# Product keys: for the second tile of a pair the eight heads are summed on TensorE alone

## The chip, the cores and the metric

One core of a Trainium2 chip runs the whole program in one launch. The metric is the device time of one execution in microseconds (us); the figure for the kernel before is the median of three runs. An engine runs its own queue of instructions in order and meets the others only at semaphores.

## The reference

Two layers act on x of shape (2, 2048, 256), each of the form x + attention(norm(x)) + ffn(norm(x)). The first layer's "ffn" is the product-key part, and it alone is touched:

```python
s0 = einsum('bshq,kq->bshk', q0, k0)       # 8 heads, 32 keys, cosine scores
s1 = einsum('bshq,kq->bshk', q1, k1)
ts0, ti0 = top_k(s0, 4); ts1, ti1 = top_k(s1, 4)
comb_s = ts0[..., :, None] + ts1[..., None, :]    # 16 pairs, all kept
comb_i = ti0[..., :, None] * 32 + ti1[..., None, :]
w   = softmax(comb_s)
eh  = gelu(einsum('bshkd,bsd->bshk', expert_down[idx], hidden))
out = einsum('bshko,bshk->bso', expert_up[idx], eh * w)
```

There are 256 experts and indices above 255 are taken as 255. Since the softmax of a sum of two scores is a product of two softmaxes, each head's weights over 256 experts are an outer product of 8 rows by 32 columns, plus a correction at expert 255. The weights of the eight heads are summed, multiplied by the gelu of x times all experts' down vectors, and applied to the up vectors.

## The kernel before

The program is a sequence of stages, each in its own block: `norm_first`, `ssm`, `product_keys`, `norm_project`, `attention`, `attention_out`, `moe`. No engine begins the next block before all have left the one before. `product_keys` handles the 4096 tokens as 32 tiles of 128 tokens, two tiles making a pair (16 pairs, k = 0 to 15), and two pairs making a block of 512 tokens. `rounds` unrolls four steps in a loop; the last four steps (pairs 12 to 15) are written out as `final`, without the work for later blocks.

What each engine does in the step of a pair, in its own order:

- **TensorE** (`step`, L788): in an odd pair `norms` of a coming block; in an even pair `pieces`, four query chunks of a coming block (L759), two of them each waiting until ScalarE has emptied the bank (`piece_out`, L835); then `scores` (L784) for the pair three ahead; then L800, the sums of the heads: for each of the two tiles and each half e of the 256 experts it multiplies `prod` of one head by the identity and accumulates in PSUM (`pT`), so that the result is both summed over heads and turned. It waits for `prod_ok` before each tile. Then `turn_norms` (odd), L809 (the output, waits for `gw_ok`) and, in an even pair, two more `pieces` of the down projection.
- **ScalarE**: `gates` (L853, gelu), `exps` (L864), `raw` (L860, scores out of PSUM), `queries` (L835, L840), `roots` (L846).
- **GpSimd** (`step`, L901): `scale` (L896) for the next pair; then for each tile L911, the outer product into `prod` (128 x 2048, after `a0_ok` and after `summed` has freed the buffer of the pair before), L916, which adds heads 4 to 7 onto heads 0 to 3, and L920, one column for the clipped expert, which signals `prod_ok`.
- **VectorE** (`step`, L1017): for the next pair `best` (L958, MAX8), every second time `inverse`, `onto_res` of the pair before (L1015), `mark` (L970), `mask` (L977), `sums`, `shares` (ending in L997 and L1001, which signals `a0_ok`); then `leave` of this pair (L1010), which waits for both tiles of L800 and signals `gw_ok`.

The order is fixed by the program text of each queue. `prod`, `a0`, `ex` and the raw scores have two buffers each (for `prod` one per tile of the pair).

Of the kernel before, what the change touches and what calls it, by code (L numbers as in the profile page):

```python
# [16 lines left out]
ALU = mybir.AluOpType  # L17
# [17 lines left out]
PK_HEADS, QD, NKEY, TOPK_DIM = 8, 64, 32, 4  # L35
# [651 lines left out]
def product_keys(nc, sem, res, normT, ident, weights, stats):  # L687
# [6 lines left out]
    SCORES = SETS * NKEY  # L694
    PAIRS = TILES // 2
    PIECES = QCH + DC
    with ExitStack() as c:
        def sb(name, shape, dt=F32):
            return c.enter_context(nc.sbuf_tensor("pk_" + name, shape, dt))
# [14 lines left out]
        prod = sb("prod", [P, 2, PK_HEADS, PK_EXP])  # L714
# [28 lines left out]
        with nc.Block() as block:  # L743
            @block.tensor
            def _(pe):

                pe.nop().then_inc(piece_out, 2)
                pe.nop().then_inc(root_ok, 1)
                pe.nop().then_inc(inv_ok, 1)
                pe.nop().then_inc(s_ok, 1)  # L750
                pe.nop().then_inc(gw_ok, 1)
                pe.nop().then_inc(o_left, 1)

                def pieces(b, which):
                    for x in which:
                        w, at = (weights.wq, x) if x < QCH else (weights.down, x - QCH)
                        pe.wait_ge(piece_out, b * PIECES + x + 1)
                        for d in range(DC):
                            last = nc.tensor.matmul(pQ[:, x % 2, :], w[:, d, at * P:(at + 1) * P], normT[:, d, bass.ds(b * BLK, BLK)],  # L759
                                                    start=d == 0, stop=d == DC - 1)  # L760
                        last.then_inc(piece, 1)

                def norms(b):

                    pe.wait_ge(sq_ok, b + 1)
                    pe.wait_ge(root_ok, b + 1)
                    for m in range(QCH):
                        last = nc.tensor.matmul(pN[32 * m:32 * (m + 1), :], weights.halves[:], qs[:, m, :], start=True, stop=True,
                                                tile_position=(0, 32 * m))
                    last.then_inc(n2_ok, 1)  # L770

                def turn_norms(b):
                    pe.wait_ge(root_ok, b + 2)
                    pe.wait_ge(inv_ok, b * 2 + 1)
                    for t in range(SUB):
                        last = nc.tensor.transpose(pI[:, t * P:(t + 1) * P], nrm[:, t * P:(t + 1) * P], ident[:])
                    last.then_inc(norm_turned, 1)

                def scores(k, b, h, p):
                    pe.wait_ge(piece_out, b * PIECES + QCH + 2)  # L780
                    pe.wait_ge(s_ok, k + 1)
                    for t in range(2):
                        for m in range(QCH):
                            last = nc.tensor.matmul(pS[:, t, m * P:(m + 1) * P], qn[:, h, m, (p * 2 + t) * P:(p * 2 + t + 1) * P],  # L784
                                                    weights.keys[:], start=True, stop=True)
                    last.then_inc(sc_ok, 1)

                def step(n, b, i, final):  # L788
                    if i % 2 and not final:
                        norms(b + 2 + i // 2)  # L790
                    if i % 2 == 0 and not final:
                        pieces(b + 2 + i // 2, range(QCH))
                    if not (final and i >= 1):
                        scores(n + 3, b + (i + 3) // 2, (i + 3) // 2 % 2, (i + 3) % 2)
                    pe.wait_ge(gw_ok, n + 1)
                    for t in range(2):
                        pe.wait_ge(prod_ok, n * 2 + t + 1)
                        for e in range(DC):
                            for x in range(PK_HEADS // 2):
                                last = nc.tensor.matmul(turned[:, e, t * P:(t + 1) * P], prod[:, t, x, e * P:(e + 1) * P], ident[:],  # L800
                                                        start=x == 0, stop=x == PK_HEADS // 2 - 1)
                        last.then_inc(summed, 1)
                    if i % 2 and not final:
                        turn_norms(b + 2 + i // 2)
                    pe.wait_ge(gw_ok, n + 2)
                    pe.wait_ge(o_left, n + 1)
                    for t in range(2):
                        for e in range(DC):
                            last = nc.tensor.matmul(pO[:, t * D:(t + 1) * D], gw[:, e, t * P:(t + 1) * P], weights.upw[:, e, :],  # L809
                                                    start=e == 0, stop=e == DC - 1)  # L810
                    last.then_inc(o_ok, 1)
                    if i % 2 == 0 and not final:
                        pieces(b + 2 + i // 2, range(QCH, PIECES))

                for b in range(2):
                    pieces(b, range(QCH))
                    norms(b)
                    turn_norms(b)
                    if b == 0:
                        for k in range(2):  # L820
                            scores(k, 0, 0, k)
                    else:
                        scores(2, 1, 1, 0)
                    pieces(b, range(QCH, PIECES))
                rounds(pe, step)

            @block.scalar
            def _(act):
                def queries(b, h):
# [3 lines left out]
                    for m in range(QCH):  # L833
                        act.wait_ge(piece, b * PIECES + m + 1)
                        nc.scalar.activation(qn[:, h, m, :], pQ[:, m % 2, :], ACT.Identity, scale=stats.gain[:],  # L835
# [52 lines left out]
            @block.gpsimd  # L888
            def _(pool):

                def scale(k, b, h, slot):
                    pool.wait_ge(s_ok, k + 2)
                    pool.wait_ge(inv_ok, b * 2 + 3)
                    if not isinstance(k, int) or k > 1:
                        pool.wait_ge(prod_ok, k * 2 - 2)
                    nc.gpsimd.tensor_tensor(ex[:, slot].rearrange("p t (a k) -> p (t a) k", k=NKEY),  # L896
                                            s_[:, slot].rearrange("p t (a k) -> p (t a) k", k=NKEY),
                                            inv[:, h, slot * 2 * SETS:(slot + 1) * 2 * SETS].unsqueeze(2).broadcast_to((P, 2 * SETS, NKEY)),
                                            ALU.mult).then_inc(scaled, 1)

                def step(k, b, i, final):  # L901
                        slot = i % 2
                        if not (final and i == 3):
                            scale(k + 1, b + (i + 1) // 2, (i + 1) // 2 % 2, (i + 1) % 2)
                        pool.wait_ge(a0_ok, k + 1)
                        for t in range(2):
                            pool.wait_ge(summed, k * 2 + t + 1)
                            first = a0[:, slot, t].unsqueeze(3)
                            second = ex[:, slot, t].rearrange("p (h f b) -> p h f b", h=PK_HEADS, f=2)[:, :, 1:2, :]
                            shape = (P, PK_HEADS, ROWS_IN, NKEY)  # L910
                            nc.gpsimd.tensor_tensor(prod[:, t].rearrange("p h (a b) -> p h a b", a=ROWS_IN),  # L911
                                                    first.broadcast_to(shape), second.broadcast_to(shape), ALU.mult).then_inc(multiplied, 1)

                            pool.wait_ge(last_ok, k + 1)
                            pool.wait_ge(multiplied, (k * 2 + t) * 2 + 1)
                            nc.gpsimd.tensor_tensor(prod[:, t, 0:PK_HEADS // 2], prod[:, t, 0:PK_HEADS // 2],  # L916
                                                    prod[:, t, PK_HEADS // 2:], ALU.add).then_inc(multiplied, 1)
                            pool.wait_ge(multiplied, (k * 2 + t) * 2 + 2)
                            clipped = prod[:, t, 0, PK_EXP - 1:]
                            nc.gpsimd.tensor_tensor(clipped, clipped, last_w[:, slot, t], ALU.add).then_inc(prod_ok, 1)  # L920

                scale(0, 0, 0, 0)
                rounds(pool, step)

            @block.vector
# [1321 lines left out]
```

## Time and profile before

| what | value |
|---|---|
| median of three runs | 2096.83 us (2096.05 to 2097.67) |
| the profiled execution, its own time | 2097.07 us |
| its span in the trace | 2095.3 us |
| mean granted TensorE clock | 0.925 of full |
| busy in the whole span | TensorE 86%, VectorE 68%, ScalarE 45%, GpSimd 27% |
| `product_keys` in the trace | about 384 to 681 us |
| L916 | 32 instructions, 79.7 us busy |
| L800 | 512 matmul records, 75.3 us busy |

An fp32 matmul leaves two records in the trace, so 512 records of L800 are 256 matmuls: 16 pairs, 2 tiles, 2 halves, 4 heads. In the timelines neighbouring instructions of one kind are merged: "x16" is then a count of records. Ends of matmuls are modelled, so a row of them can reach a little over the start of the next.

### The profile page before, as it was taken

What the parts mean: (1) busy time and instruction counts of PE and PEld (TensorE: products, weight loads), DVE (VectorE), ACT (ScalarE), POOL (GpSimd) and SP (SyncE); (2) the same over time, 40 slices, a digit from 0 to 9 for tenths busy, and PEclk for the clock granted to TensorE, in tenths of its full rate; (3) what the DMA queues carried; (4) which work ended last, traced back from release to release, by engine and by line L of the source; (5) the groups of instructions that cost most, each with busy time, mean ns of one, the idle gap of its engine ahead of it and who ended that gap; (6) DMA issues with size and microseconds to landing.
All of it is one profiled execution on the core that took longest, in us unless ns stands there. A gap on an engine that the chain in (4) does not pass through costs nothing. (4 is left out here: it accounts for less than half of the span.)

```text
span 2095.3 us, 32464 instructions
## 1 busy us (share of the span) xinstructions
PE 1796.3 (86%) x10219; PEld 916.0 (44%) x10306; DVE 1422.4 (68%) x3931; ACT 952.2 (45%) x1278; POOL 570.9 (27%) x454
## 2 busy tenths in 40 slices
PE   4999998788875784488999999899999998899997
PEld 4444555466564452122322222222222226678776
DVE  7458886589895887488888888788888842211121
ACT  4014332534340564255766776577656673121211
POOL 4000000388887565400101010101010012222221
PEclk7899999899997896688999999999999999999999
DMA  4200000000000367220303030403021006232320
GB/s 151 102 0 1 0 0 0 1 1 0 1 0 0 128 181 185 79 47 1 72 1 72 2 73 1 62 13 72 2 54 19 1 1 252 70 124 80 128 74 12
DMA packets 66749, 108.15 MB, mean 52 GB/s; under 512 B 15480, under 2 KB 50430, under 8 KB 64048
## 3 DMA queue, kind: packets, MB, share of 16 engines
q1 hardware_dynamic: 61232, 95.12, 16.7%
q0 software_dynamic: 5376, 11.27, 1.6%
q8 instruction: 74, 1.21, 0.3%
q14 instruction: 67, 0.55, 0.1%
HBM read 69.49 MB, written 40.18 MB: 52 GB/s over the span
## 5 line engine op out<-in xcount | busy, mean ns | idle before, releaser
L1862 DVE TENSOR_REDUCE at_peak<-at_pM 128x1 f32<-128x512 f32 (+3 forms) x1152 | 705.4, 657 | 144.8 <-PE at_pM L1723 82.3
L1821 ACT ACTIVATE at_prob<-at_pS 128x1024 f32<-128x1024 f32 (+3 forms) x640 | 541.5, 895 | 291.2 <-PE at_pS L1756 168.5
L1771 PE MATMUL at_pO<-at_prob,op_v 128*17 128x512 f32 (+3 forms) x2560 | 298.7, 539 | 29.9 <-POOL at_prob L1682 28.7
L1756 PE MATMUL at_pS<-op_q,op_k 97*128 97x512 bf16 (+7 forms) x1193 | 309.7, 362 | 9.2 <-ACT at_prob L1821 2.5
L1723 PE MATMUL at_pM<-op_k,op_q 64*128 64x512 bf16 (+3 forms) x1280 | 235.3, 373 | 69.3 <-DVE at_peak L1862 52.2
L1682 POOL TENSOR_SCALAR_AFFINE_SELECT at_prob<-at_prob 128x512 f32<-128x512 f32 x128 | 81.5, 637 | 773.0 <-ACT at_prob L1821 772.7
L1723 PEld LDWEIGHTS at_pM<-op_k,op_q 64*128 64x128 bf16 x1280 | 65.0, 94 | 390.2 <-DVE at_peak L1862 340.3
L1756 PEld LDWEIGHTS at_pS<-op_q,op_k 97*128 97x128 bf16 (+1 forms) x1280 | 95.0, 99 | 141.6 <-ACT at_prob L1821 59.5
L2070 PE MATMUL me_pH<-me_xT,ex_w 128*128 128x320 f32 x512 | 141.1, 437 | 0.6 <-DVE me_xT L2119 0.6
L2080 PE MATMUL me_pO<-ex_w,me_h 128*128 128x256 f32 x640 | 139.7, 379 | 0.6 <-ACT me_h L2101 0.6
L2080 PEld LDWEIGHTS me_pO<-ex_w,me_h 128*128 128x128 f32 x640 | 120.9, 190 | 17.4 <-ACT me_h L2101 1.1
L896 POOL TENSOR_TENSOR pk_ex<-pk_s,pk_inv 128x1024 f32<-128x1024 f32 x16 | 30.6, 1914 | 342.8 <-ACT pk_s L860 340.7
L911 POOL TENSOR_TENSOR pk_prod<-pk_a,pk_ex 128x2048 f32<-128x2048 f32 x32 | 116.4, 3638 | 24.3 <-DVE pk_a L1001 18.5
L2070 PEld LDWEIGHTS me_pH<-me_xT,ex_w 128*128 128x128 f32 x512 | 98.3, 192 | 41.4 <-issue 2.4
L800 PE MATMUL pk_pT<-ident,pk_prod 128*128 128x128 f32 x512 | 75.3, 312 | 36.5 <-POOL pk_prod L920 36.5
L2101 ACT ACTIVATE me_h<-me_pH,me_b1e 128x320 f32<-128x320 f32 x128 | 67.5, 527 | 78.8 <-PE me_pH L2070 78.8
L2132 DVE TENSOR_TENSOR me_eo<-me_pO,ex_b 128x256 f32<-128x256 f32 x40 | 17.0, 425 | 122.3 <-PE me_pO L2080 122.3
L2119 DVE COPY me_xT<-me_pX 128x256 f32<-128x256 f32 x40 | 15.5, 419 | 122.5 <-PE me_pX L2058 122.5
L800 PEld LDWEIGHTS pk_pT<-ident,pk_prod 128*128 128x128 f32 x512 | 71.3, 224 | 39.9 <-POOL pk_prod L920 30.7
L1771 PEld LDWEIGHTS at_pO<-at_prob,op_v 128*17 128x17 f32 x2560 | 42.5, 95 | 100.6 <-issue 72.3
L970 DVE MATCH_REPLACE8 pk_rep<-pk_top,pk_s 128x32 f32<-128x32 f32 x512 | 82.6, 177 | 0.0
L2164 POOL DMA_INDIRECT out<-me_eo,me_at x40 | 39.9, 998 | 152.8 <-DVE me_eo L2135 152.8
(242 smaller groups left out, 2542.8 us busy)
## 6 DMA issues: line engine op xcount, KB each, us to landing
ex_w<-in_w SPq DMA_DIRECT2D x16, 1024.0 KB, 8.2
split_rows<-pj_parts SPq DMA_DIRECT2D x32, 384.0 KB, 3.9
op_q<-split_rows SPq DMA_DIRECT2D x96, 128.0 KB, 3.7
op_k<-split_rows SPq DMA_DIRECT2D x96, 128.0 KB, 3.9
moe_in<-ss_empty SPq DMA_DIRECT2D x20, 258.0 KB, 4.4
ex_xe<-moe_in SPq DMA_DIRECT2D x8, 645.0 KB, 4.3
v_padded<-pj_vp SPq DMA_DIRECT2D x32, 136.0 KB, 3.2
op_v<-v_padded SPq DMA_DIRECT2D x8, 544.0 KB, 3.6
```

The costliest lines, as they stand in the source:

```text
L800: last = nc.tensor.matmul(turned[:, e, t * P:(t + 1) * P], prod[:, t, x, e * P:(e + 1) * P], ident[:], start=x == 0, stop=x == PK_HEADS // ...
L911: nc.gpsimd.tensor_tensor(prod[:, t].rearrange("p h (a b) -> p h a b", a=ROWS_IN), first.broadcast_to(shape), second.broadcast_to(shape), ...
L970: last = nc.vector.match_replace(self.rep3[:, a, :], top[:, a, :], self.s3[:, a, :], -1000.0)
L1682: nc.gpsimd.affine_select(block, block, [[0, HPG], [1, P]], ALU.is_ge, zero, base=0, channel_multiplier=-1).then_inc(cut, 1)
L1723: last = nc.tensor.matmul(to[odd], q[s][at, odd, r, i * P:(i + 1) * P], k[s][at, odd, r, ch * BLK:ch * BLK + width], start=True, stop=ch < ...
L1756: last = nc.tensor.matmul(pS[:, pair, odd, r * P:], k[s][0:ROWS_OF[odd], odd, pair, kt * P:(kt + 1) * P], q[s][0:ROWS_OF[odd], odd, pair, ...
L1771: last = nc.tensor.matmul(pO[32 * h:32 * h + VCOLS, r * P:], v[s][:, kt, h * VCOLS:(h + 1) * VCOLS], prob[:, step % RING, h, r * P:], star ...
L1821: nc.scalar.activation(prob[:, step % RING, pair * 2:pair * 2 + 2, r * P:], pS[:, pair, :, r * P:], ACT.Exp, scale=HD ** -0.5).then_inc(p_ ...
L1862: nc.vector.tensor_reduce(peak[:, pairs[0]:pairs[-1] + 1, odd, qs, ch], pM[:, bank, 0:len(pairs) * width].rearrange("p (r k) -> p r k", r= ...
L2070: last = nc.tensor.matmul(pH[:, n % 4, 0:HC], w1[s][:, d, f * P:(f + 1) * P], xT[s][:, d, k * HC:(k + 1) * HC], start=d == 0, stop=d == DC ...
L2080: last = nc.tensor.matmul(pO[:, t % 2, 0:D], h[:, f, t * P:(t + 1) * P], w2[s][:, f, :], start=f == 0, stop=f == FC - 1)
L2101: nc.scalar.activation(h[:, n // 2, (n % 2) * HC:(n % 2 + 1) * HC], pH[:, n % 4, 0:HC], ACT.Relu, bias=b1e[:, n // 2:n // 2 + 1]).then_inc ...
```

## The change

For the first tile of each pair nothing is different. For the second tile GpSimd no longer runs L916, and TensorE's L800 sums eight heads in place of four. The counts of the semaphore `multiplied`, on which GpSimd waits for itself, follow the missing increment.

```diff
+    HEADS_LEFT = (PK_HEADS // 2, PK_HEADS)
...
                     for t in range(2):
                         pe.wait_ge(prod_ok, n * 2 + t + 1)
                         for e in range(DC):
-                            for x in range(PK_HEADS // 2):
+                            for x in range(HEADS_LEFT[t]):
                                 last = nc.tensor.matmul(turned[:, e, t * P:(t + 1) * P], prod[:, t, x, e * P:(e + 1) * P], ident[:],
-                                                        start=x == 0, stop=x == PK_HEADS // 2 - 1)
+                                                        start=x == 0, stop=x == HEADS_LEFT[t] - 1)
                         last.then_inc(summed, 1)
...
                             pool.wait_ge(last_ok, k + 1)
-                            pool.wait_ge(multiplied, (k * 2 + t) * 2 + 1)
-                            nc.gpsimd.tensor_tensor(prod[:, t, 0:PK_HEADS // 2], prod[:, t, 0:PK_HEADS // 2],
-                                                    prod[:, t, PK_HEADS // 2:], ALU.add).then_inc(multiplied, 1)
-                            pool.wait_ge(multiplied, (k * 2 + t) * 2 + 2)
+                            pool.wait_ge(multiplied, k * 3 + t * 2 + 1)
+                            if HEADS_LEFT[t] < PK_HEADS:
+                                nc.gpsimd.tensor_tensor(prod[:, t, 0:PK_HEADS // 2], prod[:, t, 0:PK_HEADS // 2],
+                                                        prod[:, t, PK_HEADS // 2:], ALU.add).then_inc(multiplied, 1)
+                                pool.wait_ge(multiplied, k * 3 + 2)
                             clipped = prod[:, t, 0, PK_EXP - 1:]
                             nc.gpsimd.tensor_tensor(clipped, clipped, last_w[:, slot, t], ALU.add).then_inc(prod_ok, 1)
```

## Rows read from the trace of the kernel before

**Rows 1.** Table by stretches: from:to, length, busy us (instructions) of each engine, granted clock.

```profile
core 0: us, PE busy (x) PEld busy (x) DVE busy (x) ACT busy (x) POOL busy (x), PEclk, DMA share, GB/s
425.40:609.77 184.37, 156.82 (x814) 110.52 (x815) 172.11 (x1198) 72.52 (x77) 164.09 (x78) 0.95 0.00 1
```

**Rows 2.** Timeline of VectorE, L1010: start, length, instruction, idle time before.

```profile
425.40 0.69 DVE L1010 TENSOR_TENSOR pk_gw<-pk_g,pk_pT 128x512 f32<-128x512 f32 x1 [4.90 <-PE pk_pT L800]
440.20 0.68 DVE L1010 TENSOR_TENSOR pk_gw<-pk_g,pk_pT 128x512 f32<-128x512 f32 x1
...
473.17 0.67 DVE L1010 TENSOR_TENSOR pk_gw<-pk_g,pk_pT 128x512 f32<-128x512 f32 x1
490.05 0.69 DVE L1010 TENSOR_TENSOR pk_gw<-pk_g,pk_pT 128x512 f32<-128x512 f32 x1
507.45 0.69 DVE L1010 TENSOR_TENSOR pk_gw<-pk_g,pk_pT 128x512 f32<-128x512 f32 x1 [0.80 <-PE pk_pT L800]
...
609.77 0.69 DVE L1010 TENSOR_TENSOR pk_gw<-pk_g,pk_pT 128x512 f32<-128x512 f32 x1 [0.55 <-PE pk_pT L800]
626.05 0.68 DVE L1010 TENSOR_TENSOR pk_gw<-pk_g,pk_pT 128x512 f32<-128x512 f32 x1
643.63 0.69 DVE L1010 TENSOR_TENSOR pk_gw<-pk_g,pk_pT 128x512 f32<-128x512 f32 x1 [1.36 <-PE pk_pT L800]
...
675.61 0.69 DVE L1010 TENSOR_TENSOR pk_gw<-pk_g,pk_pT 128x512 f32<-128x512 f32 x1 [10.59 <-PE pk_pT L800]
```

**Rows 3.** Timeline of VectorE, the mask L977, L1001 and one L958.

```profile
394.50 1.23 DVE L977 SCALAR_TENSOR_TENSOR pk_ex<-pk_rep,pk_ex 128x1024 f32<-128x1024 f32 x1
...
398.47 0.28 DVE L1001 TENSOR_TENSOR pk_a<-pk_ex,pk_share 128x128 f32<-128x128 f32 x1
...
483.73 3.14 DVE L977 SCALAR_TENSOR_TENSOR pk_ex<-pk_rep,pk_ex 128x1024 f32<-128x1024 f32 x1
...
489.85 0.28 DVE L1001 TENSOR_TENSOR pk_a<-pk_ex,pk_share 128x128 f32<-128x128 f32 x1
...
499.87 1.43 DVE L977 SCALAR_TENSOR_TENSOR pk_ex<-pk_rep,pk_ex 128x1024 f32<-128x1024 f32 x1
...
544.11 3.07 DVE L958 MAX8 pk_top<-pk_s 128x8 f32<-128x32 f32 x32 [2.44 <-issue]
```

**Rows 4.** Timeline of GpSimd around pairs 3 to 5, and one row of pair 15.

```profile
483.44 2.36 POOL L916 TENSOR_TENSOR pk_prod<-pk_prod 128x1024 f32<-128x1024 f32 x1
485.88 1.05 POOL L920 TENSOR_TENSOR pk_prod<-pk_prod,pk_last_w 128x1 f32<-128x1 f32 x1
...
490.29 3.64 POOL L911 TENSOR_TENSOR pk_prod<-pk_a,pk_ex 128x2048 f32<-128x2048 f32 x1 [1.37 <-DVE pk_a L1001]
...
496.58 3.64 POOL L911 TENSOR_TENSOR pk_prod<-pk_a,pk_ex 128x2048 f32<-128x2048 f32 x1
...
503.58 0.19 POOL L920 TENSOR_TENSOR pk_prod<-pk_prod,pk_last_w 128x1 f32<-128x1 f32 x1
503.85 1.91 POOL L896 TENSOR_TENSOR pk_ex<-pk_s,pk_inv 128x1024 f32<-128x1024 f32 x1
...
659.01 3.63 POOL L911 TENSOR_TENSOR pk_prod<-pk_a,pk_ex 128x2048 f32<-128x2048 f32 x1 [3.06 <-DVE pk_a L1001]
```

**Rows 5.** Timeline of TensorE, the sums L800 of five pairs.

```profile
434.39 1.95 PE L800 MATMUL pk_pT<-ident,pk_prod 128*128 128x128 f32 x16
...
485.64 3.74 PE L800 MATMUL pk_pT<-ident,pk_prod 128*128 128x128 f32 x32
...
619.83 1.95 PE L800 MATMUL pk_pT<-ident,pk_prod 128*128 128x128 f32 x16
...
639.81 3.79 PE L800 MATMUL pk_pT<-ident,pk_prod 128*128 128x128 f32 x16 [3.88 <-POOL pk_prod L920]
...
671.79 3.78 PE L800 MATMUL pk_pT<-ident,pk_prod 128*128 128x128 f32 x16 [4.23 <-POOL pk_prod L920]
```

## The prediction

> **What bounds the kernel now.** The page was read first for where this code lies: `product_keys` fills roughly 384 to 681 us, and the table by stretches gives it two parts. In the first [rows 1] VectorE and GpSimd are busy for 93% and 89% of the time and TensorE for 85%, so no engine is plainly the bound and shares decide nothing; order in time does. I therefore put the timelines of VectorE, GpSimd and TensorE side by side and followed one landmark through all sixteen pairs: L1010, `leave`, where VectorE takes the summed tiles from PSUM. I call it G(k) for pair k.
>
> G(1) is at 440.20 and G(11) at 609.77 [rows 2]: 169.57 us for ten pairs, 33.9 for two. Within them 473.17 to 490.05 is 16.88 and 490.05 to 507.45 is 17.40. The reader is to see three chains between two G.
>
> *VectorE with the lock.* From G the mask (L977) starts after 9.82 where the pair has no `inverse` (490.05 to 499.87) and after 10.56 where it has (473.17 to 483.73); from the mask's start to that of L1001 are 3.97 when nothing disturbs it (394.50 to 398.47), and the next G may start 0.20 later (489.85 to 490.05) [rows 2, 3]. Undisturbed that is 13.99 or 14.73, so 28.7 for two pairs. It isn't undisturbed: the mask takes 1.23 at 394.50 and 3.14 at 483.73. GpSimd's add L916 began at 483.44 and ran 2.36, to 485.80; the mask ended 1.07 after that, at 486.87, and L920 behind the add took 1.05 where it takes 0.19 elsewhere [rows 3, 4]. One waits for the whole instruction of the other. The Trainium skill, "SBUF — State Buffer", section "Who interferes with whom", has this as an exclusive lock on the ports that the two engines share; the trace agrees, with 3.14 against 1.23.
>
> *GpSimd.* L911 of the pair's first tile starts 0.44 after L1001 starts (489.85, 490.29), that of the second tile 6.29 later (496.58), and the next L896 (1.91 long) at 503.85 [rows 3, 4]. So the present loop is: mask released by the second add, then L1001, then L911, L916, L911, L916 again.
>
> *TensorE.* In an even pair everything from G(odd) to its first sum is back to back or paced by ScalarE's evictions: 473.17 to 485.64 is 12.47, and the other even pairs repeat it. Both sums (L800) then take 3.74 for sixteen matmuls, 0.234 each at full clock, and G can follow 0.20 behind: 16.4 of the 16.88 is already TensorE. In an odd pair the first sum is 8.99 after G (425.40, 434.39) and takes 1.95 [rows 2, 5].
>
> **The change, part by part.**
>
> *Removed:* sixteen adds of 2.36 on GpSimd [rows 4], one per pair, 38 us of busy time. With it goes a wait on GpSimd itself. GpSimd is not the chain left over, so I credit none of the 38 directly. From L911 of the first tile to the next L896 it will take 6.29 + 3.72 + 0.27 = 10.28: the 3.72 is the distance from 496.58 to an add without a hold (3.64 and the gap), the 0.27 that from 503.58 to 503.85 [rows 4].
>
> *Added:* eight matmuls to the second sum, 8 x 0.234 = 1.87 at the full clock, 8 x 0.47 = 3.78 at half (the first eight took 3.79 at 639.81) [rows 5]. The three edits of semaphore counts cost nothing: they only follow the missing increment.
>
> *Ten middle pairs, TensorE.* Even: 12.47 + 3.74 + 1.87 + 0.20 = 18.3. Odd: 8.99 + 1.87 + 3.74 + 0.20 = 14.8. Two pairs: 33.1.
>
> *The same pairs, the others.* Call G of an even pair 0. The odd pair's L911 starts at about -0.5, the second product is ready at 9.7 at the latest and TensorE, which comes to it at 8.99 + 1.87 = 10.86, doesn't wait. GpSimd's L896 runs from 9.8 to 11.7 at the latest, or, since an even pair's L1001 is done 2 to 3 us ahead of TensorE in the new order, already from about 7.9 to 9.8. VectorE's mask comes at 9.82, just behind it, and the next G is possible at 13.99, under 14.8. In the even pair (G at 14.8) L1001 fell at 13.8, L911 starts at 14.2, L896 runs 24.5 to 26.4; the mask is there at 25.4, is held to 26.4, ends at 27.5, and G is possible at 30.4, under 33.1. So VectorE and GpSimd have 0.8 and 2.7 us to spare and TensorE sets the pace. VectorE's one long pause without a releaser, 2.44 before 544.11 [rows 3], falls in an even pair and is covered by the 2.7; without that cover it costs 2.4 once. TensorE's wait before the odd sum (the reason why sums ran partly at half clock) goes, so I take the full clock.
>
> Five times (33.91 - 33.1) is 4.1 gained.
>
> *The start.* G(0) was set by the sums (425.40); they end 1.87 later: G(0) 427.27. G(1) then follows after 14.8, as before (440.20 - 425.40). So 1.9 lost.
>
> *The last four pairs* have no query pieces. Pair 12: first sum 10.06 after G(11) [rows 2, 5], then 1.87 + 3.74 + 0.1 gives 15.8, against 16.28 before: 0.5 gained. Pair 13: L911 starts with G(12), the second product meets the mask (9.82) and is ready at 11.2; sixteen matmuls take 3.74 at full clock, 7.55 at half. At 639.81 eight ran at half and the work after them at full, so I take eight of each, 5.65: 16.9 against 17.58, 0.7 gained, bounds 2.6 gained to 1.2 lost. Pair 15's L911: VectorE is no longer held (before, G(13) at 643.63 was followed by a mask held behind the second add), which gives 1.2. Pair 15 itself: 10.3 from L911 to the product, then sixteen matmuls; the sum at 671.79 was wholly at half clock, so 7.55: 17.9 against 16.6 before (L911 at 659.01 [rows 4] to 675.61), 1.3 lost, bounds 2.5 gained to 1.3 lost.
>
> *Sum:* 4.1 - 1.9 + 0.5 + 0.7 + 1.2 - 1.3 = 3.3 gained. Everything behind 675.61 is moved as a block. The span of 2095.3 becomes 2092.0, the profiled execution's 2097.07 becomes 2093.8, and against the median of 2096.83 it is 2093.5, as the execution profiled ran 0.24 above the median. With the two bounds of the clock the gain runs from 1.4 to 8.9.
>
> **The rivals.**
>
> *A. The lock's removal is worth its full price.* If TensorE's chain gave way (the wait of ScalarE in the middle of 12.47 being slack and not pace), two pairs would fall to VectorE's undisturbed 28.7: 5 x (33.9 - 28.7) = 26, less the 1.9 at the start, so 2072. For it: the mask is stretched in nearly every pair. Against: from 473.17 to 485.64 TensorE never waits for GpSimd or VectorE. By the skill's rule of the exclusive lock alone, with TensorE left out, this would be the result. A chance of 0.05.
>
> *B. Same mechanism, clock kinder.* The two late sums run at full clock, or the pairs before G(1) lose less: gain 4.2 to 9. The tail's bounds carry it; 0.31.
>
> *C. Slower: TensorE at half clock in the middle.* TensorE keeps two pauses in a pair (about 0.9 around G, 0.65 for ScalarE). If an even pair's 24 matmuls fall to half, that pair costs 5.6 more; each odd one that does costs the same, as nothing else there is slack by more than 0.8. It decides from two such pairs on; three give +13, 2110. Against: in 473.17 to 490.05, with the same pauses, the sixteen matmuls took 3.74, the full clock [rows 5]. With it I count the mask arriving just behind a 3.64 product instead of a 2.36 add, up to 3.6 held, over the 0.8 of odd pairs: 2.8 for each. Chance 0.09.
>
> *D. The forecast itself, which cannot be told from nothing:* my own sum (3.3) is inside the 0.2% (4.2 us) that a measurement of this kernel tells from no change. With the cases where gains in the middle and losses in the tail cancel, 0.55.
>
> **How the numbers follow.** Forecast: a gain of 1 to 4.2, 0.55. Faster by over 0.2%, A and B, 0.36. Slower by over 0.2%, C, 0.09. The likeliest is 2093.5. The range takes in the clock's bounds (1.4 to 8.9 gained, 2088 to 2095.4) and, upward, one lost pair of C's smaller kind: 2088.5 to 2099. A and most of C stay outside, 0.1 together, and some 0.1 for what I mis-sized.
>
> **What would show it.** GpSimd 38 us less busy; L800 384 matmuls instead of 256 (768 records instead of 512); in even pairs 18.3 from G to G, ended by TensorE, in odd ones 14.8; G waits for L800 in almost every pair, GpSimd's L911 waits longer for L1001; masks at 1.2 in odd pairs and about 2.1 in even ones; G(1) near 442.1, G(11) near 607.6, the last G near 672.3. I am wrong if even pairs are well under 18 (A), if the granted clock between 442 and 608 is under 0.95 (C), or if the last sums are not at half clock.

## The result, and the profile after

The changed kernel takes 2086.62 us (median of five, 2085.04 to 2087.74) against 2096.83 (2096.05 to 2097.67): a ratio of 0.9951, 95% interval 0.9936 to 0.9966. That is 10.2 us faster, where 3.3 were forecast and 2088.5 was the low end of the range.

The table by stretches, G(0) to G(11) and G(11) to VectorE's first instruction of the next stage (where every figure here for "the next stage" and for the length of the stage ends), answers to [rows 1]:

```profile
core 0: us, PE busy (x) PEld busy (x) DVE busy (x) ACT busy (x) POOL busy (x), PEclk, DMA share, GB/s
428.23:608.55 180.32, 167.48 (x990) 122.26 (x991) 159.82 (x1198) 71.42 (x76) 129.53 (x67) 1.00 0.00 1
608.55:671.70 63.15, 43.34 (x252) 39.00 (x250) 45.91 (x331) 8.64 (x9) 45.08 (x23) 0.84 0.00 1
```

In the loop TensorE has gone from 85% to 93% busy and its clock is granted in full (1.00, before 0.95); GpSimd has gone from 89% to 72%. What those shares mean is in the timelines. VectorE, pairs 3 and 4 (the answer to [rows 2] and [rows 3]; the lines L977, L1001 and L1010 are now L979, L1003 and L1012):

```profile
470.64 1.91 DVE L979 SCALAR_TENSOR_TENSOR pk_ex<-pk_rep,pk_ex 128x1024 f32<-128x1024 f32 x1
475.30 0.28 DVE L1003 TENSOR_TENSOR pk_a<-pk_ex,pk_share 128x128 f32<-128x128 f32 x1
475.50 0.68 DVE L1012 TENSOR_TENSOR pk_gw<-pk_g,pk_pT 128x512 f32<-128x512 f32 x1
486.08 2.96 DVE L979 SCALAR_TENSOR_TENSOR pk_ex<-pk_rep,pk_ex 128x1024 f32<-128x1024 f32 x1
491.85 0.28 DVE L1003 TENSOR_TENSOR pk_a<-pk_ex,pk_share 128x128 f32<-128x128 f32 x1
493.71 0.69 DVE L1012 TENSOR_TENSOR pk_gw<-pk_g,pk_pT 128x512 f32<-128x512 f32 x1 [1.58 <-PE pk_pT L801]
```

GpSimd over the same time, with its add now L918 and its scaling L897 (the answer to [rows 4]):

```profile
482.05 3.63 POOL L912 TENSOR_TENSOR pk_prod<-pk_a,pk_ex 128x2048 f32<-128x2048 f32 x1
485.76 0.19 POOL L922 TENSOR_TENSOR pk_prod<-pk_prod,pk_last_w 128x1 f32<-128x1 f32 x1
486.04 1.91 POOL L897 TENSOR_TENSOR pk_ex<-pk_s,pk_inv 128x1024 f32<-128x1024 f32 x1
492.29 3.64 POOL L912 TENSOR_TENSOR pk_prod<-pk_a,pk_ex 128x2048 f32<-128x2048 f32 x1 [4.34 <-DVE pk_a L1003]
```

G(3) to G(4) is 18.21, and VectorE stands 1.58 us before G(4) waiting for TensorE. The mask is still held, now behind the scaling: 486.04 + 1.91 = 487.95, and the mask ends at 489.04, again 1.09 later. It costs nothing there, because GpSimd and VectorE are both ahead; GpSimd waits 4.34 for L1003. In odd pairs there is less room. The row of G(3) (475.50) has no wait for TensorE, so VectorE ended last there, and in pair 9 of this trace the mask was held for 2.98 us and the pair took 16.0 in place of 14.5.

TensorE in pair 4 and through the tail (the answer to [rows 5]; the sums are L801, the output is L810, a row of 32 records is a second tile of sixteen matmuls, one of 48 both tiles, 24 matmuls):

```profile
487.98 5.52 PE L801 MATMUL pk_pT<-ident,pk_prod 128*128 128x128 f32 x48
...
618.69 6.53 PE L801 MATMUL pk_pT<-ident,pk_prod 128*128 128x128 f32 x48
626.00 1.99 PE L810 MATMUL pk_pO<-w_upw,pk_gw 128*128 128x256 f32 x8 [0.78 <-DVE pk_gw L1012]
631.28 3.53 PE L801 MATMUL pk_pT<-ident,pk_prod 128*128 128x128 f32 x16 [3.29 <-POOL pk_prod L922]
635.11 3.84 PE L801 MATMUL pk_pT<-ident,pk_prod 128*128 128x128 f32 x32 [0.29 <-POOL pk_prod L922]
...
660.11 2.02 PE L801 MATMUL pk_pT<-ident,pk_prod 128*128 128x128 f32 x16 [0.87 <-POOL pk_prod L922]
663.93 3.84 PE L801 MATMUL pk_pT<-ident,pk_prod 128*128 128x128 f32 x32 [1.80 <-POOL pk_prod L922]
668.55 1.99 PE L810 MATMUL pk_pO<-w_upw,pk_gw 128*128 128x256 f32 x8 [0.78 <-DVE pk_gw L1012]
```

The last row but one is the surprise: sixteen matmuls in 3.84 us, where eight took 3.78 at 671.79 before [rows 5]. They ran at full clock.

Laid against the forecast, with a second pair of traces, both kernels on one chip (these executions took 2095.55 and 2086.09 us):

| stretch | before | changed | difference | forecast |
|---|---|---|---|---|
| first scaling (L896) to G(1) | 54.2 | 56.1 | +1.8 | +1.9 |
| G(1) to G(11) | 169.3 | 164.7 | -4.7 | -4.1 |
| G(11) to G(12) | 16.3 | 16.4 | 0.0 | -0.5 |
| G(12) to G(13) | 17.3 | 15.2 | -2.1 | -0.7 |
| G(13) to G(15) | 32.3 | 29.2 | -3.1 | +0.1 |
| G(15) to the next stage | 5.7 | 3.9 | -1.8 | 0 |
| product keys, sum | 295.1 | 285.3 | -9.8 | -3.3 |

In the first pair of traces the same rows give +1.5, -3.8, +0.4, -3.6, -3.4 and -1.8. The loop came out nearly as worked out; the tail, not.

### The profile page after: what moved, and what is told of

Same layout as the page of the kernel before. It is cut to its first block and busy times, and to the rows that moved or that the text cites. A ratio compares the mean times of both kernels' runs of the same rounds, so it can differ in the third digit from the quotient of the medians.

```text
span 2086.0 us, 33035 instructions
## 1 busy us (share of the span) xinstructions
PE 1821.5 (87%) x10562; PEld 935.3 (45%) x10562; DVE 1404.6 (67%) x3931; ACT 951.5 (46%) x1278; POOL 524.1 (25%) x438
## 3 DMA queue, kind: packets, MB, share of 16 engines
q8 instruction: 75, 1.23, 0.3%
## 5 line engine op out<-in xcount | busy, mean ns | idle before, releaser
L1773 PE MATMUL at_pO<-at_prob,op_v 128*17 128x512 f32 (+3 forms) x2560 | 298.8, 539 | 29.2 <-POOL at_prob L1684 28.8
L1758 PE MATMUL at_pS<-op_q,op_k 128*128 128x512 bf16 (+7 forms) x1280 | 319.2, 366 | 3.8 <-ACT at_prob L1823 2.5
L912 POOL TENSOR_TENSOR pk_prod<-pk_a,pk_ex 128x2048 f32<-128x2048 f32 x32 | 116.4, 3636 | 60.5 <-DVE pk_a L1003 54.6
L897 POOL TENSOR_TENSOR pk_ex<-pk_s,pk_inv 128x1024 f32<-128x1024 f32 x16 | 33.6, 2102 | 346.3 <-ACT pk_s L861 343.8
L801 PE MATMUL pk_pT<-ident,pk_prod 128*128 128x128 f32 x768 | 95.7, 287 | 11.1 <-POOL pk_prod L922 11.1
L801 PEld LDWEIGHTS pk_pT<-ident,pk_prod 128*128 128x128 f32 x768 | 93.6, 203 | 12.9 <-issue 9.2
```

Of the source, the lines that this page charges most:

```text
L1758: last = nc.tensor.matmul(pS[:, pair, odd, r * P:], k[s][0:ROWS_OF[odd], odd, pair, kt * P:(kt + 1) * P], q[s][0:ROWS_OF[odd], odd, pair, ...
L1773: last = nc.tensor.matmul(pO[32 * h:32 * h + VCOLS, r * P:], v[s][:, kt, h * VCOLS:(h + 1) * VCOLS], prob[:, step % RING, h, r * P:], star ...
```

## The experiments

### The two halves of the change

Heads are chosen by loop or tail; `multiplied` is counted to fit. For the tail alone:

```diff
-    HEADS_LEFT = (PK_HEADS // 2, PK_HEADS)
+    LOOP = ((4, 4), (4, 4), (4, 4), (4, 4))    # step i of four, tile t
+    TAIL = ((4, 8), (4, 8), (4, 8), (4, 8))
```

> The change in the last four pairs alone (12 to 15); pairs 0 to 11 as in the kernel before. Theory 1 (most of the gain lies in the tail, where the last sums and the last output ran at full clock in the changed kernel and at half before): G(11) to the next stage shrinks from 71.5 to about 63, so some 8.3 us faster than before, near 2088.5. Theory 2 (the tail gains what the prediction said, and the rest of the 10 us came from elsewhere in the program): 2.1 us faster, near 2094.7.

Measured: 2093.11 us, ratio to before 0.9986 (0.9977 to 0.9995), 3.6 us less by the medians: between the two theories and near neither. In its trace G(11) to the next stage is 66.8, not 63.

> The change in pairs 0 to 11 alone; the last four as before. Theory 1: only TensorE's chain counts, 1.5 to 1.9 lost at the start and 3.8 to 4.1 gained in ten pairs, so 2.2 us faster than before, near 2094.6, and the two halves add up to the whole. Theory 2: whatever the tail doesn't explain must be here or be lost when the change is split: 6 to 8 us faster, near 2089.5.

Measured: 2097.40, ratio 1.0006 (0.9997 to 1.0015). Neither theory holds by the totals: the halves add up to 2.8 us gained, the whole to 10.2. The traces say where the rest is. The product-key stage is 290.4 us with the tail alone and 292.6 with the loop alone, against 295.6 (before) and 285.0 (whole): gains of 5.2 and 3.0, together 8.2 of 10.6. In these two traces the rest is lost later, in attention. The rows of the peaks' reduction (count, durations, first and last start), first before, then with the tail alone:

```profile
L1862 DVE TENSOR_REDUCE at_peak<-at_pM x1152: 416/681/696, 823.7 to 1703.2; 128x1 f32<-128x512 f32 x141, 128x1 f32<-128x384 f32 x25, 128x2 f32<-128x256 f32 x24, 128x2 f32<-128x512 f32 x2
```

```profile
L1879 DVE TENSOR_REDUCE at_peak<-at_pM x1152: 415/682/696, 818.6 to 1702.5; 128x1 f32<-128x512 f32 x141, 128x1 f32<-128x384 f32 x25, 128x2 f32<-128x256 f32 x24, 128x2 f32<-128x512 f32 x2
```

That is 879.5 against 883.9 us for the same instructions. With the loop alone it is 883.8, in the changed kernel 880.1. The granted clock differs from place to place in it: 0.96 before and 0.91 with the tail alone in one stretch of 80 us (from 1603.0 and from 1597.9), but 0.93 and 0.96 in the 80 us ahead of that, so these two stretches don't tell where the 4 us are lost. The execution traced with the tail alone took 2095.87, 2.8 over the median of its eleven (2092.09 to 2097.90), so its attention may be longer than in most of them. What holds is that a total carries up to 4 us from a stage that the edit doesn't touch.

### The clock in the tail, by itself

```diff
+                FILL = ((0, 1), (3, 3), (2, 4), (1, 4))
+                def keep_clock(count):
+                    for _ in range(count):
+                        nc.tensor.matmul(pQ[:, 0, :], ident[:], normT[:, 0, 0:BLK], start=True, stop=True)
...
+                    if final and i == 0:
+                        pe.wait_ge(piece_out, BLOCKS * PIECES + 2)
+                        keep_clock(3)
...
                     for t in range(2):
+                        if final:
+                            keep_clock(FILL[i][t])
                         pe.wait_ge(prod_ok, n * 2 + t + 1)
```

> The kernel before, with extra matmuls on TensorE in the last four pairs, 512 columns each, into a PSUM bank that nobody reads, placed where TensorE sat idle; nothing else is changed and no result of them is used. Theory 1 (the clock): the granted clock from 610 to 680 rises from 0.76 to 0.9 or more, the second sums of pairs 13 to 15 take 1.95 in place of 3.78 and the last output 1.99 in place of 3.78; 4 to 5 us faster, near 2092.3. Rival 3 (the tail's gain is GpSimd's shorter work and has nothing to do with the clock): no change or slower by the filler, 2096.8 to 2098.

Measured: 2093.79 us, ratio 0.9987 (0.9978 to 0.9996). The granted clock from 610 to 680 us is 0.92 against 0.76, and the stage is 291.6 us against 295.6: 4.0 gained by work that nobody needs. The median shows 2.9. The execution traced was the longest of the eleven, 2097.94: its attention took 883.3, 3.8 more than before, so its own total shows no gain at all. TensorE at the end of its tail (L792 is the filler, L811 the sums, L820 the output):

```profile
651.05 3.60 PE L792 MATMUL pk_pQ<-normT,ident 128*128 128x512 f32 x8
656.18 2.05 PE L811 MATMUL pk_pT<-ident,pk_prod 128*128 128x128 f32 x16 [1.53 <-POOL pk_prod L931]
...
668.87 3.60 PE L792 MATMUL pk_pQ<-normT,ident 128*128 128x512 f32 x8
672.30 1.95 PE L811 MATMUL pk_pT<-ident,pk_prod 128*128 128x128 f32 x16
675.03 1.99 PE L820 MATMUL pk_pO<-w_upw,pk_gw 128*128 128x256 f32 x8 [0.78 <-DVE pk_gw L1021]
```

The last sum takes 1.95 (before, 3.78) and the last output 1.99; of the other two second sums pair 14's came near the 1.95 forecast and pair 13's did not (2.73), and the output of pair 13 went the other way (3.78, before 1.99). This is the theory of the clock, and rival 3 falls as the sole reason. How much of the changed kernel's gain GpSimd's shorter work explains is another question; the two parts of the edit taken alone answer it below. In this execution one filler was also in the way: at 672.30 the sum began without a wait, as the filler had just ended.

The same fillers, differently sized, in the changed kernel (three ahead of pair 12, then 0 and 0, 3 and 0, 4 and 1, 1 and 2 ahead of the two tiles' sums):

> The changed kernel with such extra matmuls in the last four pairs. Theory 1: what is left at half clock is pair 12's scores and sums and pair 14's sums; about 1 to 2 us faster than the changed kernel, 2085. Rival 3: no gain over the changed kernel, 2086.6 or slower.

Measured: 2088.11 (2084.88 to 2090.76), ratio to before 0.9959 (0.9945 to 0.9972), no better than the changed kernel. The clock rose (0.88 against 0.82 from 610 to 680), but the stage took 287.5 us, against 285.0 and 285.3. In pair 15 the fillers are late themselves: the product is ready at 663.53, and its sum starts at 664.73. In pair 13 it is VectorE: its mask is held for 2.84 us behind GpSimd's scaling, and the pair takes 16.6 us although its sixteen matmuls ran at full clock (3.84).

### Does it repeat

> The changed kernel again, beside the kernel before on the same chip. The two halves of the change gave 3.6 us less and 0.7 us more, the whole had given 10.2 less. Theory 4 (the halves don't add up because where TensorE's clock falls in the tail and in the attention stage depends on when each stretch begins): again 9 to 11 us faster, near 2086.5, the product-key stage 9 to 11 us shorter and attention as long as before. Rival 5 (the first measurement was a lucky chip or day): 3 to 6 us faster.

Measured: 2087.03 (2084.80 to 2087.88), ratio 0.9951 (0.9938 to 0.9965) beside runs of the kernel before on this chip.

> The kernel before once more, for its trace. Theory 4: from the first scores' scaling to the next stage 295 to 297 us as in the first trace, and the attention stage within a few us of its 964, with any difference in places where the granted clock differs. Rival 5: a product-key stage that differs by 3 us or more from one execution to the next.

Measured: 2095.55 for the one run. The stage is 295.1 us (295.6 in the first trace), attention's first matmul to the first expert 964.3 (964.1). Rival 5 falls: the gain lies in the stage each time. That the lengths repeat is what theory 4 asked for; its reason, that it matters when a stretch begins, was not tested. Yet in the changed kernel the clock is not the same from one execution to the next. Its second trace has the end of the tail so:

```profile
633.57 3.84 PE L801 MATMUL pk_pT<-ident,pk_prod 128*128 128x128 f32 x32 [1.34 <-POOL pk_prod L922]
...
647.18 3.84 PE L801 MATMUL pk_pT<-ident,pk_prod 128*128 128x128 f32 x32 [0.29 <-POOL pk_prod L922]
652.15 1.99 PE L810 MATMUL pk_pO<-w_upw,pk_gw 128*128 128x256 f32 x8 [1.14 <-DVE pk_gw L1012]
658.11 8.44 PE L801 MATMUL pk_pT<-ident,pk_prod 128*128 128x128 f32 x48 [3.96 <-POOL pk_prod L922]
```

The second sums of pairs 13 and 14 ran at full clock, and of the last pair's 24 matmuls, 5.52 at full clock and 11.3 at half, about half did (8.44). In the first trace pair 14 was the slow one (5.91 for its second tile) and pair 15 the quick one.

### Each part of the edit alone

```diff
-                                                        start=x == 0, stop=x == HEADS_LEFT[t] - 1)
+                                                        start=x == 0, stop=x == PK_HEADS // 2 - 1)
```

and the same in the range of x; the add stays away.

> GpSimd's add for the second tile is gone and TensorE's eight matmuls are not put in its place: heads 4 to 7 of every second tile are left out of the sums. Theory (TensorE's chain is what the middle runs at): the even pairs fall from 18.2 to 16.4, the odd ones from 14.6 to about 14.0 to 14.8; G(1) to G(11) about 153 to 155 us against 165.8 with the matmuls; the whole near 2072. Rival A of the prediction (VectorE and the lock set the pace of the middle): nearly no difference to the changed kernel, 2085.

Measured: 2078.47, ratio 0.9910 (0.9895 to 0.9925). G(1) to G(11) is 158.5 us, the even pairs 16.4 to 17.8, the odd ones 14.4 to 15.4. The eight matmuls cost 6.2 us in these ten pairs (164.7 - 158.5) and 8.6 in the whole. They are on the path, so rival A falls. But I had expected 153 to 155 and a total near 2072: when TensorE lets go, VectorE sets the pace, and not at its undisturbed 13.99, since the mask meets the scaling (2.10 at 465.60, G(3) 14.86 after G(2)):

```profile
455.79 0.69 DVE L1012 TENSOR_TENSOR pk_gw<-pk_g,pk_pT 128x512 f32<-128x512 f32 x1 [1.95 <-PE pk_pT L801]
465.60 2.10 DVE L979 SCALAR_TENSOR_TENSOR pk_ex<-pk_rep,pk_ex 128x1024 f32<-128x1024 f32 x1
470.65 0.68 DVE L1012 TENSOR_TENSOR pk_gw<-pk_g,pk_pT 128x512 f32<-128x512 f32 x1
```

The other part alone, the matmuls with GpSimd's add kept:

```diff
-                            for x in range(PK_HEADS // 2):
+                            for x in range((PK_HEADS // 2, PK_HEADS)[t]):
```

> GpSimd keeps its add for the second tile and TensorE sums all eight heads of it all the same, so heads 4 to 7 of the second tile count twice. Theory: even pairs 18.3 (TensorE), odd pairs 17 to 20, since the product comes as late as before and twice the matmuls follow it; G(1) to G(11) 177 to 190 against 169.6; the whole 10 to 20 us slower than before. Rival: the add costs nothing beside TensorE's longer sums (GpSimd hidden), G(1) to G(11) as in the changed kernel, 166, the whole near 2087 to 2090.

Measured: 2103.54, ratio 1.0031 (1.0020 to 1.0042). Slower, but less than I said (10 to 20 us): G(1) to G(11) is 171.3, even pairs 18.0 to 18.2, odd ones 15.2 to 17.6. The product came late as expected, but the sums behind it ran at full clock. I had priced late sums at half clock once more.

By the medians of this chip the add removed is worth 18.6 us (2097.07 to 2078.47), the matmuls alone cost 6.5, and both together give 10.0.

**The tail with each part alone.** These two traces also divide the gain of the tail. One trace each; the two of the changed kernel differ by 1.4 in the first column:

| last four pairs | G(11) to G(15) | G(15) to the next stage | granted clock, G(11) to the next stage |
|---|---|---|---|
| before (two traces) | 65.8, 65.9 | 5.7 | 0.76, 0.78 |
| matmuls added, add kept | 68.9 | 3.9 | 0.84 |
| add removed, no matmuls | 61.7 | 3.9 | 0.71 |
| the change (two traces) | 59.3, 60.7 | 3.9 | 0.84, 0.87 |

```profile
core 0: us, PE busy (x) PEld busy (x) DVE busy (x) ACT busy (x) POOL busy (x), PEclk, DMA share, GB/s
614.13:686.88 72.75, 44.13 (x252) 39.59 (x250) 48.29 (x331) 8.65 (x9) 55.10 (x27) 0.84 0.00 1
```

That is the trace with the matmuls alone; the one with the add removed has, with two of its second sums and its last output,

```profile
597.64:663.18 65.54, 42.34 (x184) 36.15 (x184) 47.90 (x331) 8.65 (x9) 44.68 (x23) 0.71 0.00 1
624.53 3.78 PE L801 MATMUL pk_pT<-ident,pk_prod 128*128 128x128 f32 x16 [1.00 <-POOL pk_prod L922]
...
642.12 3.71 PE L801 MATMUL pk_pT<-ident,pk_prod 128*128 128x128 f32 x16 [1.08 <-POOL pk_prod L922]
...
660.04 1.99 PE L810 MATMUL pk_pO<-w_upw,pk_gw 128*128 128x256 f32 x8 [0.78 <-DVE pk_gw L1012]
```

Without the add, and with the second sums still at half clock, G(11) to G(15) is 4.2 us shorter: that is GpSimd's shorter way to the product, and it is most of the change's 5.2 to 6.6. Adding eight matmuls to each pair on top of that did not lengthen the tail; it came out 1.0 to 2.4 shorter, at a clock of 0.84 and 0.87 in place of 0.71. With the add kept the same matmuls raised the clock as well, but cost 3.0 up to the last sum. So the clock's part was to make the added work free. Shorter waits did not raise it: ahead of the six sums of pairs 13 to 15 they were 11.0 us in all with the add removed (clock 0.71) and 19.0 with the matmuls alone (0.84).

### Where else the work could go

TensorE's chain is long in even pairs (18.2) and short in odd ones. So: loop with the change in odd pairs only, tail as in the changed kernel.

```diff
+    LOOP = ((4, 4), (4, 8), (4, 4), (4, 8))
+    TAIL = ((4, 8), (4, 8), (4, 8), (4, 8))
```

> In pairs 0 to 11 the change is made in odd pairs only; even pairs, where TensorE's chain from G to G was already 16.4 of 16.9, keep both adds on GpSimd. Pairs 12 to 15 as in the changed kernel. Theory (each chain gets the work where it has room): even pairs 16.4 to 16.8 in place of 18.2, odd ones still 14.6; G(1) to G(11) 155 to 157 against 164.7, and the 1.8 lost at the start comes back; some 10 us faster than the changed kernel, near 2077. Rival (the adds left in even pairs hold the mask and push the odd pairs): two pairs stay at 33, 2085.

Measured: 2087.33 (2085.49 to 2091.41), ratio 0.9962 (0.9948 to 0.9976), no faster than the changed kernel. The stage did get shorter (282.2 against 285.3), less than expected: G(1) to G(11) 161.4, with even pairs at 16.4 to 16.8 but for one of 18.1, where VectorE's pause of 2.5 us has no cover any more, and odd ones at 14.5 to 16.2. The remaining stages took 1416.7 us, against 1413.9 in the changed kernel's second trace. A gain in the stage is thus shown in one trace, and none in the total.

The same loop, and both tiles of pairs 12 to 15 on TensorE (`TAIL = ((8, 8), (8, 8), (8, 8), (8, 8))`):

> The same loop, and in pairs 12 to 15 both tiles are summed by TensorE alone, with no add on GpSimd. Theory: TensorE has room in the tail even at half clock; the last product is ready 2.4 earlier, G(11) to the next stage 60 in place of 63 to 65; near 2073. Rival: the doubled sums at half clock eat it, no faster than the kernel with one tile in the tail.

Measured: 2080.63 (2079.05 to 2082.05), ratio 0.9922 (0.9909 to 0.9936). In the tail TensorE could take all of it: 6.7 us less than with one tile by the medians, of which the stage shows 2.3 (279.9 against 282.2). G(11) to the next stage is 64.2, where 60 was expected, and the total is 7.6 over the 2073 forecast.

And with the tiles exchanged in the loop's odd pairs (`LOOP = ((4, 4), (8, 4), (4, 4), (8, 4))`):

> As the kernel before it in this list, but in the odd pairs of the loop it is the first tile that TensorE sums alone and the second that keeps its add. Theory: TensorE's sum of work is the same, but the second product comes as late as in the kernel before and VectorE's mask again meets a GpSimd instruction; odd pairs 14.6 to 15.5, no better than the other, 2073 to 2077. Rival: which tile makes no difference.

Measured: 2079.59 (2077.42 to 2080.47), ratio 0.9919 (0.9905 to 0.9932). It is the fastest of all the kernels here that compute the whole, 16.7 us under the one before, but not to be told from the other with both tiles in the tail. G(1) to G(11) is 161.2 against 161.4: which tile is summed on TensorE makes no difference there, as the rival said. The tails are the same program, yet G(11) to the next stage is 59.6 here and 64.2 in the other trace, at a granted clock of 0.94 and 0.87; the execution traced here was the fastest of its five, the other the slowest. In its tail the last pair has 32 matmuls in one row:

```profile
650.45 7.67 PE L815 MATMUL pk_pT<-ident,pk_prod 128*128 128x128 f32 x64 [1.55 <-POOL pk_prod L937]
658.89 1.99 PE L824 MATMUL pk_pO<-w_upw,pk_gw 128*128 128x256 f32 x8 [0.78 <-DVE pk_gw L1027]
```

32 matmuls in 7.67 are 0.24 each, the full clock.

The tiles of the change itself exchanged in every pair:

> The change with its tiles swapped in every pair: TensorE sums all eight heads of the first tile, GpSimd keeps the add of the second. Theory: TensorE's chain in the middle is the same length (18.2, 14.6); in the tail the last sum has eight matmuls, not sixteen, so up to 2 us come back per pair where TensorE ends last; 2084 to 2087. Rival (the saved time on GpSimd in front of the second product is what counts): the odd pairs are 1 to 2 us longer, 2090 or more.

Measured: 2089.22 (2085.05 to 2091.09), ratio 0.9965 (0.9952 to 0.9979), within what either order can give: G(1) to G(11) 165.2, G(11) to the next stage 64.0. The execution traced is the fastest of the five (2085.05); three of them took 2089.22 or more. Inconclusive against the changed kernel; neither the shorter last sum nor the later product shows.

## Why the prediction missed

**Right: what bounds the loop afterwards.** Even pairs 18.3 by TensorE's chain, odd ones 14.8: measured 18.0 to 18.2 and 14.5 to 15.1, once 16.0. Ten pairs were forecast 4.1 us shorter, and were 3.8 and 4.7 shorter. Less right: that TensorE ends last in odd pairs too. In pairs 3, 5 and 9 of the first trace it was VectorE, and the masks of pairs 3 and 4 took 1.91 and 2.96 in place of 1.2 and 2.1; the 16.0 is that. The trace without add and matmuls shows that the 1.87 of matmuls was on that path.

**Right: the start.** 1.9 lost, 1.5 and 1.8 measured.

**Right: the 38 us of GpSimd are mostly not worth time.** It waits for L1003 54.6 us in all instead of 18.5.

**Wrong: "The last four pairs".** The step that failed is the price of the eight added matmuls there. Of "sixteen matmuls take 3.74 at full clock, 7.55 at half" it took 5.65 in pair 13 and 7.55 in pair 15, where eight had taken 3.79 and 3.78 before: 5.6 us more for the two. Pair 13's sixteen took 3.84 in both traces, pair 15's 3.84 in the first, so nearly nothing was added. Pair 15 was to lose 1.3; from its L912 (653.57) to G(15) (667.81) are 14.24 us, where before it was 16.6, a gain of 2.4. In the second trace pair 15 was slower (15.0), with half of its matmuls at half clock. Pair 13 gained 3.6 and 2.1 instead of 0.7. The 3.6 is beyond my bound of 2.6: the second product was to meet the mask and be ready 11.2 after G(12); so it did in the second trace (the sum began after 11.3), but in the first the mask began only when GpSimd was done, and the sum after 9.9. Pair 12 gained nothing instead of 0.5: in the first trace its 24 matmuls took 6.53 in place of 5.6, in the second VectorE's mask was held for 2.93. To GpSimd's shorter work the sum credited 6.3 us in pairs 13 to 15 (2.6, 1.2 and 2.5, before the price of the matmuls). With the add removed and no matmuls added these pairs took 4.3 us less: the mechanism holds, its size was less, as in pair 13 the mask was held for 2.95 us and VectorE ended last.

**Missed altogether: the output behind the last sum.** "Everything behind 675.61 is moved as a block" left out that the last L809 was itself at half clock (3.78 us, in the trace before). At full clock it took 1.99, which is the 1.8 of the table's last row. Had it been in the bounds, the lower one would have been 2086.1 instead of 2088, and would have held the result.

**Why it went this way.** I carried the clock of the old tail over to the new one, as if the added matmuls had no part in it. The rows say otherwise: with the adds gone, the tail has a granted clock of 0.71 without the added matmuls and of 0.84 and 0.87 with them, and the fillers raised it from 0.76 to 0.92 with no other change. It is not the shorter waits by themselves that did it. In the changed kernel's first trace TensorE waits 11.1 us ahead of the six sums of pairs 13 to 15 (3.29, 0.29, 3.97, 0.87, 0.87 and 1.80), before it was 20.9; but without the matmuls the waits are 11.0 and the clock is the lower one. Which sum is at full clock still differs from one execution to the next, so the share of each part is known to about 1.4 us only. Why the last output ran at full clock in every variant but the one with the loop alone, at a mean clock of 0.71 as of 0.87, stays open.

**Range and rivals.** What happened is rival B's mechanism, "the two late sums run at full clock", which had part of a chance of 0.31. The 10.2 measured lie above its 4.2 to 9 all the same, as the output's 1.8 is missing from it. Rival A wanted 28.7 us for two pairs; they took 33.2 and 32.9. Rival C, TensorE at half clock in the loop, went the other way: 1.00 granted. What the forecast called most likely, a gain too small to be told from nothing, did not come: the interval of the ratio ends at 0.9966.

**Still open.** Why attention takes 879 to 881 us in most of these traces and 883 to 884 in three. Whether it is a property of the kernel is not known, as there is one trace of each of the three, and one of them is the longest of its eleven executions. Single executions of one kernel lie up to 6 us apart (2092.16 to 2097.94 with the fillers, 2085.05 to 2091.09 with the tiles exchanged). It is as large as the effect of half of this change, and in the traces it is the larger part of why the halves don't add up.

## What to carry to other kernels

Where an engine's granted clock moved with its own work, as TensorE's did here, don't price added work at the clock of the old trace: price it at both, and let every later instruction of that engine, to the end of the stage, follow both cases. Take the two parts of a move apart. Here the relief of GpSimd gave most of the tail's gain, and the matmuls in return cost nothing there as long as the add was gone; with the add kept they cost 3.0 us up to the last sum. In the loop, where TensorE's chain is the longest, they cost 6.2 us in ten pairs. So put moved work where the receiving engine has room: with both tiles of the tail on TensorE and only odd pairs changed in the loop the gain was 15.7 and 16.7 us instead of 10.2. The median shows nothing for the odd pairs by themselves (2087.33); the rest came with the tail's second tile. And compare halves by the stage they touch, since the totals here carry some 4 us from elsewhere, and look at where the execution traced lies among its fellows.

## What the runs showed of the hardware

- Useless matmuls in idle gaps made the following useful ones quicker: 3.78 to 1.95 us for eight of 128 columns, 3.78 to 1.99 for an output of four, with the granted clock of the tail at 0.92 instead of 0.76.
- Real work did the same: eight more matmuls in each of the last four pairs took the granted clock there from 0.71 to 0.84 and 0.87 without the adds, and from 0.76 to 0.84 with them. Shorter waits without more work did not (0.71).
- One execution of the same kernel can have a sum at full clock where another has half of it at half (3.84 for sixteen, against 8.44 for 24).
- The mask of VectorE and GpSimd's scaling exclude each other as the mask and the add did: 2.96 instead of 1.23, ending 1.09 after GpSimd's instruction.
